# A two-layer graph network on one core: waits left out, attention scores one group later, denominators and top scores by one product each

## The edit

Most waits whose condition is implied by another wait are left out, in the attention stage and in the layers. The stages from the scores on (`gat_e8s` to `gat_acc`) run one group later. The denominators of a group come from one product of 16 by 128 instead of four of 4 by 32; VectorE then keeps each tile's own block (`gat_own`) and sums the four (`gat_den4`, formerly a copy on ScalarE). The top scores (`dg`) are one float32 product instead of three bfloat16 parts. The window's own score is added in one operation instead of a copy and an addition. In the layers `mp_C` now comes ahead of `mp_terms`.

```diff
-        dg = sb("dg", [P, 2, S, W], BF16)
+        dg = sb("dg", [P, 2, W])
-        den4 = sb("den4", [H, 2, W])
+        den4 = sb("den4", [T * H, 2, W])
+        den16 = selw[0:T * H, 0:2, :]
-        headrep = sb("headrep", [P, P], BF16)
-        rep4 = sb("rep4", [H, P])
+        headrep = sb("headrep", [P, P])
+        rep4 = sb("rep4", [T * H, P])
...
             def gat_pen(k0, off, done=gat):
-                if reached(k0, off, 2, done):
-                    act.wait_ge(done["mx"], k0 + (off - 1))
...
-            def gat_den4(k0, off, done=gat):
-                if reached(k0, off, 2, done):
-                    act.wait_ge(done["nd"], k0 + (off - 1))
-                act.wait_ge(done["den"], k0 + (off + 1))
-                nc.scalar.copy(den4[:, off % 2, :], PS[4 + off % 2][0:H, 2 * W:3 * W]).then_inc(done["den4"], 1)
...
-                if reached(k0, off, 2) and off - 2 < stop:
-                    gat_exp(k0, off - 2)
                 if reached(k0, off, 3) and off - 3 < stop:
-                    gat_den4(k0, off - 3)
+                    gat_exp(k0, off - 3)
...
             def gat_mxs(k0, off, done=gat):
                 m, si = mx[:, off % 4, :], xT[:, bass.ds(base[off], 1)]
                 dve.wait_ge(done["mx"], k0 + (off + 1))
-                v.tensor_copy(sm[:, off % 4, 0, 0:1], si).then_inc(done["mxs"], 1)
-                v.tensor_tensor(m[:, 1:2], m[:, 0:1], si, ALU.add).then_inc(done["mxs"], 1)
+                v.tensor_tensor(sm[:, off % 4, 0, :], m, si.to_broadcast([P, 2]), ALU.add).then_inc(done["mxs"], 1)
...
             def gat_rhs(k0, off, done=gat):
-                if reached(k0, off, 2, done):
-                    dve.wait_ge(done["e8"], k0 + (off - 1))
                 dve.wait_ge(done["r2"], k0 + (off + 1))
                 m = sm[:, off % 4, :, :]
+                v.tensor_scalar(dg[:, off % 2, :], dn[:, :], m[:, 0, 1:2], None, ALU.mult)
...
-                v.tensor_tensor(dg[:, off % 2, :, :], dn[:, :].unsqueeze(1).to_broadcast([P, S, W]),
-                                m[:, :, 1:2].to_broadcast([P, S, W]), ALU.mult).then_inc(done["dg"], 1)
...
+            def gat_own(k0, off, done=gat):
+                b = off % 2
+                dve.wait_ge(done["den"], k0 + (off + 1))
+                v.tensor_tensor(den16[:, b, :].rearrange("p (t n) -> p t n", t=T),
+                                PS[4 + b][0:T * H, 2 * W:2 * W + T * W].rearrange("p (t n) -> p t n", t=T),
+                                dn[0:T * H, 0:T].unsqueeze(2).to_broadcast([T * H, T, W]), ALU.mult).then_inc(done["own"], 1)
+
+            def gat_den4(k0, off, done=gat):
+                b = off % 2
+                dve.wait_ge(done["own"], k0 + (off + 1))
+                v.tensor_reduce(den4[:, b, :], den16[:, b, :].rearrange("p (t n) -> p n t", t=T),
+                                mybir.AxisListType.X, ALU.add).then_inc(done["den4"], 1)
...
-            gat_order = ((1, gat_mx), (2, gat_e8s), (2, gat_mnew), (5, gat_tt), (1, gat_mxs), (2, gat_al0), (0,
-                gat_selT),
-                         (1, gat_ma), (2, gat_dd), (2, gat_al1), (1, gat_hi), (2, gat_mkeep), (2, gat_al2), (1, gat_r1),
-                         (0, gat_sel), (2, gat_al3), (1, gat_mid), (5, gat_acc), (1, gat_r2), (3, gat_R), (1, gat_rhs))
+            gat_order = ((1, gat_mx), (3, gat_e8s), (3, gat_mnew), (5, gat_own), (6, gat_tt), (1, gat_mxs), (3, gat_al0), (5, gat_den4), (0, gat_selT),
+                         (1, gat_ma), (3, gat_dd), (3, gat_al1), (1, gat_hi), (3, gat_mkeep), (3, gat_al2), (1, gat_r1),
+                         (0, gat_sel), (3, gat_al3), (1, gat_mid), (6, gat_acc), (1, gat_r2), (4, gat_R), (1, gat_rhs))
...
                 def mp_hidden(k0, off, done=mp):
                     dve.wait_ge(*done["rows"](l + 1, k0, off))
-                    if reached(k0, off, 2, done):
-                        dve.wait_ge(done["logit"], km + k0 + (off - 1))
                     dve.wait_ge(done["hk"], km + k0 + (off + 1))
...
-                mp_order = ((1, mp_hidden), (4, mp_E), (0, mp_selT), (1, mp_terms), (2, mp_C),
+                mp_order = ((1, mp_hidden), (4, mp_E), (0, mp_selT), (2, mp_C), (1, mp_terms),
                             (1, mp_logit), (0, mp_sel))
...
             def gat_sjT(k0, off, done=gat):
-                if reached(k0, off, 2, done):
-                    pe.wait_ge(done["mx"], k0 + (off - 1))
                 pe.wait_ge(*done["rows"](0, k0, off))
...
             def gat_e8(k0, off, done=gat):
-                if reached(k0, off, 2, done):
-                    pe.wait_ge(done["mkept"], k0 + (off - 1))
-                    pe.wait_ge(done["e8s"], k0 + (off - 1))
-                pe.wait_ge(done["selT"], k0 + (off + 1))
                 pe.wait_ge(done["rhs"], k0 + (off + 1))
...
-                pe.wait_ge(done["dg"], k0 + (off + 1))
-                for s in range(S):
-                    i = mm(PS[2 + b][:, P:P + W], headrep[:, :], dg[:, b, s, :], start=(s == 0), stop=(s == S - 1))
-                i.then_inc(done["e8"], 1)
+                mm(PS[2 + b][:, P:P + W], headrep[:, :], dg[:, b, :], start=True, stop=True).then_inc(done["e8"], 1)
...
             def gat_den(k0, off, done=gat):
-                pe.wait_ge(done["sel"], k0 + (off + 1))
                 pe.wait_ge(done["ex4"], k0 + (off + 1))
-                for t in range(T):
-                    i = mm(PS[4 + b][0:H, 2 * W:3 * W], ex4[:, b, H * t:H * t + H], sel[:, off % U, W * t:W * t + W],
-                           start=(t == 0), stop=(t == T - 1))
-                i.then_inc(done["den"], 1)
+                mm(PS[4 + b][0:T * H, 2 * W:2 * W + T * W], ex4[:, b, :], sel[:, off % U, :], start=True,
+                   stop=True).then_inc(done["den"], 1)
...
-                for lag, stage in ((0, gat_sjT), (3, gat_den), (4, gat_nd), (1, gat_e8)):
+                for lag, stage in ((0, gat_sjT), (4, gat_den), (5, gat_nd), (1, gat_e8)):
...
                 def mp_hk(k0, off, done=mp):
-                    if reached(k0, off, 2, done):
-                        pe.wait_ge(done["hidden"], km + k0 + (off - 1))
-                    pe.wait_ge(done["spread"], km + k0 + (off + 1))
                     pe.wait_ge(done["selT"], km + k0 + (off + 1))
```

More of the change, by code:

```diff
@@ L46 @@
 PREP_ABLK = PREP_IDENT + 6
-PREP_CONST = PREP_ABLK + 12
+PREP_CONST = PREP_ABLK + 13
 PREP_REL = PREP_CONST + 7
@@ L342, in gnn_kernel @@
         gat_sems = {name: sem(f"gat_{name}") for name in (
-                    "selT sel pen sjT mx dg mxs ma hi r1 mid r2 e8s den den4 rhs e8 mnew dd mkept ex ex4 "
+                    "selT sel pen sjT mx mxs ma hi r1 mid r2 e8s den own den4 rhs e8 mnew dd mkept ex ex4 "
                     "ee R nd tt acc").split()}
@@ L865, in gat_exp @@
                 if reached(k0, off, 2, done):
-                    act.wait_ge(done["den"], k0 + (off - 1))
                     act.wait_ge(done["R"], k0 + (off - 1))
@@ L888, in _ @@
                     gat_step(turn * V, off)
-            for off in range(REST + 3):
+            for off in range(REST + 4):
                 gat_step(LAST, off, REST)
@@ L897, in _ @@
                 copy_idx_extra(at)
-                for stage in (gat_pen, gat_exp, gat_den4):
+                for stage in (gat_pen, gat_exp):
                     stage(GR + at.n, 0, one_by_one(gat_sems, at.w))
@@ L1025, in _ @@
             then(v.memset(negbig[:, :], -BIG))
+            then(v.memset(mx[:, :, :], 0.0))
             then(v.memset(bn[:, 0:1], 1.0))
@@ L1081, in _ @@
             v.tensor_scalar(headrep[:, :], blkF, pF[:, 2:3], None, ALU.is_equal).then_inc(prep, 1)
-            v.tensor_scalar(rep4[:, :], blkF[0:H, :], pF[0:H, 0:1], None, ALU.is_equal).then_inc(prep, 1)
+            v.tensor_scalar(rep4[:, :], blkF[0:T * H, :], pF[0:T * H, 2:3], None, ALU.is_equal).then_inc(prep, 1)
             v.tensor_scalar(dsel[:, :], iotaF[:, 0:H], float(C), pF[:, 0:1], ALU.mult, ALU.is_equal).then_inc(prep, 1)
@@ L1117, in gat_selT @@
             def gat_selT(k0, off, done=gat):
[L1118 to L1121, removed]
+                if off % 4 == 0:
+                    dve.wait_ge(*done["offsets"](0, k0, off))
                 make_selT(k0, off, selT16, P, pF[:, 1:2], done["selT"])
             def gat_sel(k0, off, done=gat):
-                if reached(k0, off, U, done):
-                    dve.wait_ge(done["nd"], k0 + (off - U + 1))
                 make_sel(k0, off, done["sel"])
@@ L1131, in gat_mx @@
                 m = mx[:, off % 4, :]
-                if reached(k0, off, 4, done):
-                    dve.wait_ge(done["rhs"], k0 + (off - 3))
                 dve.wait_ge(done["sjT"], k0 + (off + 1))
                 dve.wait_ge(done["pen"], k0 + (off + 1))
-                if reached(k0, off, 1, done):
-                    dve.wait_ge(done["mx"], k0 + off)
                 dve.sem_inc(waited, 1)
                 v.tensor_tensor_reduce(junk[:, :], PS[off % 2][:, :], pen[:, off % 2, :], 1.0, -BIG, ALU.add, ALU.max,
```

(48 more changed lines are left out.)

## The computation

```python
# attention
alpha = (xi * a_i).sum(-1) + (xj * a_j).sum(-1)
alpha = jax.nn.leaky_relu(alpha, SLOPE)
amax = jax.ops.segment_max(alpha, dst, num_segments=N)
ex = jnp.exp(alpha - amax[dst])
denom = jax.ops.segment_sum(ex, dst, num_segments=N)
alpha = ex / (denom[dst] + 1e-16)
out = jax.ops.segment_sum(xj * alpha[..., None], dst, num_segments=N)
# three layers of message passing
hk = jax.nn.relu(e @ linA_w[l].T + linA_b[l])
w = jax.nn.sigmoid(hk @ linB_w[l].T + linB_b[l])
prop = jax.ops.segment_sum(w * x_j, dst, num_segments=N)
emb = jax.nn.relu(jnp.concatenate([h, prop], axis=1) @ lin_w[l].T + lin_b[l])
```

## The kernel as it stood

| What | Before |
|---|---|
| Median of three runs | 8166.58 us |
| Profiled execution, its own time | 8166.77 us |
| Its span in the profile | 8165.0 us |
| PE busy | 6868.1 us (84%), 26411 instructions |
| DVE busy | 5683.2 us (70%), 21428 instructions |
| ACT busy | 1171.1 us (14%) |
| POOL busy | 5974.8 us (73%), 6318 instructions |
| Chain that ended last | POOL 61%, issue 22%, PE 7%, DVE 4%, DMA 3% |
| Gathers of the attention stage (L730, `gat_rows`) | 1564, 952 ns each, 1489.6 us |
| Gathers of the three layers (L730, `mp_rows`) | 4692, 947 ns each, 4444.1 us |

### One profiled run, no edit

The page is one execution under the profiler, slowest core; times in us unless marked ns, Lnnn a source line. Parts: engine busy times, 40 slices in busy tenths (PEclk is TensorE's granted clock), DMA queues, the critical chain, the costliest instruction groups (busy, mean ns, idle before and its releaser), DMA issues.

```text
span 8165.0 us, 116678 instructions
## 1 busy us (share of the span) xinstructions
PE 6868.1 (84%) x26411; PEld 4755.2 (58%) x26412; DVE 5683.2 (70%) x21428; ACT 1171.1 (14%) x3727; POOL 5974.8 (73%) x6318
## 2 busy tenths in 40 slices
PE   6888888888888888888888888888888888888888
PEld 5777777777555555555555555555555555555555
DVE  6888888888666666666666666666666666666666
ACT  3333333333300000000010000000001000000001
POOL 6777777777477777777757777777776777777776
PEclk6555555555555555555555555555555555555555
DMA  6444444444333333333344333434334333333343
GB/s 164 130 130 132 130 130 130 130 130 124 104 111 113 110 113 110 113 111 112 109 120 113 110 113 110 113 110 113 110 106 125 111 113 110 113 110 113 110 113 102
DMA packets 388914, 954.11 MB, mean 117 GB/s; under 512 B 118848, under 2 KB 165872, under 8 KB 388308
## 3 DMA queue, kind: packets, MB, share of 16 engines
q0 software_dynamic: 300288, 820.39, 35.0%
q1 hardware_dynamic: 81956, 127.65, 5.3%
q10 hardware_dynamic: 6356, 3.20, 0.2%
HBM read 919.67 MB, written 31.13 MB: 116 GB/s over the span
## 4 chain that ended last, share of the span: by engine, by line
POOL 61%; issue 22%; PE 7%; DVE 4%; DMA 3%; DVEq 1%; POOLq 1%; ACT 0%; ACTq 0%; SPq 0%
POOL G L730 61%; DMA G<-gat_rows,idx 2%; PE ps L1825 1%; PE ps L1727 1%; PE ps L1816 1%; DMA G<-mp_rows,idx 1%; DVEq L1101 1%; PE ps L1689 1%; DVE weighted L1249 0%; PE ps L1779 0%; POOLq L725 0%; PE ps L1780 0%; PE ps L1807 0%; PE ps L1724 0%; PE ps L1716 0%
## 5 line engine op out<-in xcount | busy, mean ns | idle before, releaser
L730 POOL DMA_INDIRECT G<-mp_rows,idx x4692 | 4444.1, 947 | 1563.0 <-issue 1421.9
L1816 PE MATMUL ps<-ring 128*128 128x512 f32 x2346 | 2398.9, 1126 | 404.3 <-DVE ring L1473 402.0
L1825 PEld LDWEIGHTS ps<-selw,G 128*128 128x128 f32 x9384 | 2143.3, 333 | 15.2 <-issue 15.2
L1825 PE MATMUL ps<-selw,G 128*128 128x32 f32 x9384 | 2058.2, 384 | 5.6 <-DVE selw L1512 5.6
L1488 DVE TENSOR_TENSOR pen<-ps,G 128x512 f32<-128x512 f32 x1173 | 811.0, 691 | 1715.7 <-DMA G<-mp_rows,idx 1637.1
L730 POOL DMA_INDIRECT G<-gat_rows,idx x1564 | 1489.6, 952 | 492.6 <-issue 458.4
L1807 PEld LDWEIGHTS ps<-scaled,hwin 128*128 128x128 f32 x1564 | 399.2, 311 | 1461.8 <-DVE hwin L1456 1445.2
L942 ACT ACTIVATE gate<-logit,params 128x4 f32<-128x4 f32 x1173 | 348.7, 297 | 5499.5 <-DVE logit L1505 5499.5
L1816 PEld LDWEIGHTS ps<-ring 128*128 128x128 f32 x2346 | 599.1, 316 | 498.5 <-DVE pen L1488 484.5
L1807 PE MATMUL ps<-scaled,hwin 128*128 128x128 f32 x1564 | 600.3, 487 | 297.9 <-DVE hwin L1456 296.7
L1496 DVE SCALAR_TENSOR_TENSOR junk<-pen,ps 128x512 f32<-128x512 f32 x1173 | 796.2, 679 | 2.4 <-issue 2.3
(11 more groups left out here) (203 smaller groups left out, 5877.8 us busy)
## 6 DMA issues: line engine op xcount, KB each, us to landing
G<-mp_rows,idx POOLq DMA_INDIRECT x4692
ring<-rel_dst SPq DMA_DIRECT2D x98, 512.0 KB, 4.3
ring<-rel_dst_tiles SPq DMA_DIRECT2D x288, 128.0 KB, 3.4
G<-gat_rows,idx POOLq DMA_INDIRECT x1564
mp_rows<-acc SPq DMA_DIRECT2D x36, 512.0 KB, 3.0
gat_rows<-ring SPq DMA_DIRECT2D x16, 384.0 KB, 4.2
ring<-in_x SPq DMA_DIRECT2D x48, 64.0 KB, 1.8
out<-ring SPq DMA_DIRECT2D x12, 256.0 KB, 2.4
```

The costliest lines, as they stand in the source:

```text
L730: pool.indirect_dma_start(out=Grows[:, u, t, :], out_offset=None, in_=table, in_offset=bass.IndirectOffsetOnAxis(ap=columns(stage, off)[:, ...
L1816: mm(PS[off % 2][:, :], ownT[:, off % 4, :], spread[:, off % 2, :], start=True, stop=True).then_inc(done["hk"], 1)
L1825: i = mm(PS[2 + off % 2][:, 0:W], Grows[:, off % U, t, 0:D], selw[:, off % 4, W * t:W * t + W], start=(t == 0), stop=(t == T - 1))
```

## Forecast, written ahead of the run

GpSimd's gathers were taken to set the pace in both edge stages, which would stay; only the attention stage's drain grows: 8166.6 + 2.5 = 8169 us, range 8158 to 8180 us.

## Measured

New time over old: 1.0067, so slower.

| What | After |
|---|---|
| Median of eight runs | 8221.42 us (8218.83 to 8223.49) |
| Kernel before beside it, eight runs | 8166.65 us (8165.82 to 8168.28) |
| Ratio | 1.0067, 95% interval 1.0056 to 1.0078 |
| Profiled execution, its own time | 8221.54 us |
| Its span in the profile | 8219.7 us |

What follows compares the result with a forecast made beforehand.

Steps and rivals of the forecast that it cites:

- GpSimd sets the pace in both edge stages, and what changes on TensorE and VectorE is off that path: Attention and message passing: GpSimd's gathers, 1.257 and 1.251 us each, set the pace; what the change removes is off that path.
- TensorE gets fewer and shorter products: Attention stage: the change leaves TensorE fewer and shorter products, off GpSimd's path; no separate time given.
- VectorE's wait for the scores (127.7 us in 900) vanishes: Attention groups: VectorE's wait for the scores, 127.7 us in 179 groups, 0.7 us each, should vanish with the extra lag.
- VectorE rises from 4.1 to about 4.4 us busy per group, still under the pace: Attention groups: two small operations, about 0.4 us, are added and a copy lost; VectorE stays under 5.03 us per group.
- Buffers come free one group later without harm, and in the layers nothing changes: Gather buffers come free one group later, with two groups of margin remaining; in message passing dropped waits cost or give nothing.
- The drain adds about 2.5 us: End of the attention stage: one more step after the last rows adds about 2.5 us, once.
- So the paces stay: Both edge stages: the gathers' pace was to stay unchanged, about 5.03 us per attention group of 4 gathers.
- 0.1 us for one gather in four, 39 less 9 us: Attention stage, slower case: contention grows, 391 gathers take 0.1 us more, giving about 8199 us; chance of slower 4%.
- The 9 us of contention that are already paid: Attention stage: gathers take 6 ns longer than in message passing, 1564 x 6 ns; without it, about 8160 us.

## Afterwards

### Why the prediction failed: a queue position, not a busy share

**The main cause.** The change put a 0.35 us reduction on VectorE directly ahead of the compare that makes the selection matrix. Gathers that start beside that pair then take up to 1.33 us instead of 0.95. The attention stage's 1564 gathers, which set its pace, rose from 952 to 986 ns in the mean, 52.8 of the 54.8 us. With the denominators alone put back (the four small products and the copy on ScalarE, without the reduction and the operation that feeds it, all else as changed), the kernel took 8155.7 us beside 8154.7 for the kernel before (1.0001). With reduction and compare in the other order it took 8164.2 beside 8155.2 (1.0012).

**Where the gathers are held.** The timelines between 300 and 1900 us show it. In the changed kernel 194 gathers lose 15 ns or more to the pair, 42.3 of the 48.1 us that all lose there. They start anywhere from 0.18 us ahead of the compare's start to 0.20 us behind it, and each is held until 0.20 to 0.22 us behind it. With a short operation ahead of the compare (denominators put back, or the other order) the hold ends at the same place, 0.22 us behind the compare's start, but hardly any gather that starts less than 0.09 us behind it is held. So the 140 gathers of the changed kernel that start between 0.175 us ahead of the compare and 0.06 us behind it all take 1.10 to 1.33 us; with the denominators put back 67 such gathers take 0.94 to 0.97 us, in the other order 39 take 0.94 to 0.96. The compare itself is late (0.45 us or more) only where a gather is about 0.5 us under way when it starts, in 166 of 319 groups before the change, and not every time even then: in the other order 40 compares met such a gather and took 0.33 us. A late compare costs nothing, as VectorE has time to spare, and it has become rare with the change.

That fits a compare that claims what both need while it is still queued behind the reduction. The trace records no claim, so this is inferred, and two runs speak against the simple form of it. With a 0.14 us operation between the two, most of the gathers that lose are held only until 0.04 us after that small operation's start, ahead of the compare. With the compare moved four operations on, gathers that start in the first 0.15 us of the reduction take up to 1.10 us. That the order of the two operations matters is shown by the runs; how the claim works stays open. The Trainium skill (SBUF — State Buffer, section "Who interferes with whom") says that a VectorE operation in a two-port mode, which a `tensor_scalar` such as the compare can enter if its operands meet the conditions, and GpSimd take a shared pair of ports as a lock, that the one that issues first keeps it for its whole instruction, and that on this chip a `tensor_reduce` never contends. The traces agree in part: with the reduction's input in PSUM most of the loss stayed (0.42%), and in the changed kernel gathers in the reduction's first 0.10 us took 0.95 us; but gathers that start up to 0.18 us ahead of the compare's span are held as well, and the loss in the reduction's first 0.15 us, with the compare moved on, is not explained.

**Two things together.** The later lag and the dropped waits changed where in a group VectorE meets GpSimd: 239 of 1240 gathers start within 0.25 us of the compare, against 63 of 1273 before. Alone that costs nothing: with the denominators put back there are still 238 of 1275. The reduction alone, added to the kernel before, cost 0.22% with 57 such gathers; most of its loss lay elsewhere (6.7 of 23.0 us beside the compare), so it also moved VectorE against other gathers. Another 6.1 us of it lie at a small copy directly behind another operation, so the compare is not the only operation that holds gathers. Both together cost 0.67%.

Step by step:

- *GpSimd sets the pace in both edge stages, and what changes on TensorE and VectorE is off that path.* GpSimd sets the pace: its waits are the same 0.3 us of issue. But VectorE's work was not off the path, as the last step shows.
- *TensorE gets fewer and shorter products.* Fewer, but longer: the top scores' product takes 401 ns in float32 instead of 188 ns in bfloat16, the denominators' 408 ns instead of 238 ns. TensorE was busy 806.1 instead of 749.5 us in 900. That did no harm: with the denominators alone put back it was as busy (7053.6 us against 7058.7 us over the whole span), and the loss was gone.
- *VectorE's wait for the scores (127.7 us in 900) vanishes.* It did, but 126.3 us of waiting for the weighted product took its place; VectorE waits for data that GpSimd brings, wherever the wait stands.
- *VectorE rises from 4.1 to about 4.4 us busy per group, still under the pace.* It stayed under: 741.5 us in 698 / 4 = 174.5 groups, 4.25 us. The two new operations take 0.27 and 0.35 us, not 0.4 us together. The busy time was the wrong quantity to look at.
- *Buffers come free one group later without harm, and in the layers nothing changes.* Held: no gather of the attention groups waits over 0.3 us for VectorE, and the layers' gathers take 947 ns as before.
- *The drain adds about 2.5 us.* Held: the wait between the stages rose by 2.8 us.
- *"So the paces stay."* This is the step that failed. The contention between VectorE's work and the gathers was seen in the timeline, priced at 0.1 us for one gather in four, 39 less 9 us, left out of the sum and given a small chance. (The 9 us of contention that are already paid came from 6 ns per gather; 952 and 947 ns give 5 ns, 8 us.) Measured: the gathers took 52.8 us more; 140 of 1240, one in nine, took 1.1 us or more, the slowest 1.33. The 0.1 us was the size of a collision in the kernel before, where a short operation stands ahead of the compare. The two new operations were counted by their busy time, but not placed: the reduction went directly ahead of the one operation that already met gathers, as its 0.35 and 0.55 us in the trace before showed.

### What to carry to other kernels

Where GpSimd's gathers set the pace, look at what an added VectorE operation stands next to, not only at whether VectorE has time for it. An operation on the free engine whose duration jumps between two values (here 0.35 and 0.55 us) is meeting the busy engine. Do not put a long one directly ahead of it: here the other order, or one short operation between, took 80% of the loss away. A change of lag or order shifts how often the two meet (from 5 to 19 in 100 gathers here), so compare the mean duration of the pacing operation first.

### What the runs showed of the hardware

- An indirect gather on GpSimd takes 0.95 us undisturbed and up to 1.33 us beside VectorE; a gather that is about 0.5 us under way can instead lengthen VectorE's bfloat16 compare of 128x512 from 0.35 to 0.55 us. What VectorE runs ahead of the compare decides where the gathers begin to be held: from 0.18 us ahead of its start behind a 0.35 us reduction, from about 0.09 us behind its start after a 0.17 us operation; the hold ends 0.21 to 0.22 us behind it in both.
- A single 0.14 us operation between the 0.35 us reduction and the compare took the kernel from a ratio of 1.0067 to 1.0013, with nearly as many gathers beside the compare (202 of 1268).
- The reduction of 16x128 to 16x32 float32 takes 0.35 us from SBUF and 0.27 us from PSUM.
